# A chunked LSTM-like recurrence: products of the state's change, with the old states' products preloaded

### What is the reference?

```python
def step(carry, xs):
    h, c = carry
    xi_t, xf_t, xg_t, xo_t = xs          # x @ U + b, rows of 256
    i_t = sigmoid(xi_t + h @ V_i)
    g_t = tanh(xg_t + h @ V_c)
    o_t = sigmoid(xo_t + h @ V_o)
    c_new = h * c + i_t * g_t
    h_new = o_t * tanh(c_new)
    return ((h_new, c_new), h_new)
(_, _), hs = lax.scan(step, (h0, c0), (xi, xf, xg, xo))   # 2500 steps
```

### What does the change do?

The state is no longer split. Each round keeps its states in fp16 in rows (`rows_h`), contiguous over the chunks. From round 1 on, every step multiplies by the weights only the change of the state against the same step of the round before: VectorE forms `old - new` with a scan over pairs, rounded to fp16, and the weights are stored negated. The products of the old state, which are known ahead, are preloaded into the banks of the next step (`preload_old`): with `Vhi` alone in round 1, with `Vhi` and `Vlo` in the later rounds. Round 0 runs as coarse steps with one fp16 state. Round 1's coarse part falls away: all its 80 steps run in the new way. The gate inputs are kept as two fp16 parts, the second formed by VectorE in the gate input stage, and are preloaded by six fp16 products in place of three fp32 ones. On VectorE a step of rounds 1 to 3 has two scans, the fp32 store, the fp16 store of the row (behind a wait for the old row's products), and the negation of the old row. The first and last 8 steps of these rounds are written out, since the first takes its state from the neighbour chunk's column and the last preloads from it.

```diff
@@ rounds
-            steps(1, 0, COARSE, False)
-            steps(1, COARSE, L, True)
+            steps(1, 0, L, True)
@@ ScalarE, store_gates
-                    dest = xg[:, 0:L, b * CH + TC * s:b * CH + TC * s + TC].rearrange("p t c -> p c t")
-                    nc.scalar.activation(dest, ps[n % 4][:, 0:TW].rearrange("p (c t) -> p c t", c=TC),
+                    nc.scalar.activation(gate_columns(s, b, 0), ps[n % 4][:, 0:TW].rearrange("p (c t) -> p c t", c=TC),
...
@@ VectorE
+            def gate_rests(s):
+                for b in range(3 * KH):
+                    n = s * 3 * KH + b
+                    dve.wait_ge(S["g_stored"], n + 1)
+                    nc.vector.scalar_tensor_tensor(
+                        out=gate_columns(s, b, 1), in0=ps[n % 4][:, 0:TW].rearrange("p (c t) -> p c t", c=TC),
+                        scalar=gcol[:, b // KH, b % KH:b % KH + 1], in1=gate_columns(s, b, 0),
+                        op0=ALU.add, op1=ALU.subtract).then_inc(S["g_rest"], 1)
...
                         nc.vector.tensor_tensor_scan(pairs[:, new].rearrange("p n o -> p (n o)"),
...
-                        dve.wait_ge(S["tc_done"], n + (u + 1))
-                        nc.vector.tensor_tensor(h_hi[:, new], go, tc, ALU.mult) \
-                            .then_inc(S["hhi_done"], 1)
-                        nc.vector.tensor_tensor(h_new, kc(go), kc(tc), ALU.mult) \
-                            .then_inc(S["h_f32"], 1)
-                        dve.wait_ge(S["h_f32"], n + (u + 1))
-                        nc.vector.tensor_tensor(kc(h_lo[:, new]), h_new, kc(h_hi[:, new]), ALU.subtract) \
-                            .then_inc(S["hlo_done"], 1)
+                        if full:
+                            m = (r - 1) * L + j * UN
+                            nc.vector.tensor_scalar(old_h, kept, -1.0, None, ALU.mult).then_inc(S["old_set"], 1)
+                            dve.wait_ge(S["old_set"], m + (u + 1))
+                            dve.wait_ge(S["tc_done"], n + (u + 1))
+                            nc.vector.tensor_tensor_scan(news[:, new], factors_h.rearrange("p n o -> p (n o)"),
+                                                         terms_h.rearrange("p n o -> p (n o)"),
+                                                         0.0, ALU.mult, ALU.add).then_inc(S["new_done"], 1)
+                        else:
+                            dve.wait_ge(S["tc_done"], n + (u + 1))
+                            nc.vector.tensor_tensor(chunks(new_h[new], 1), go, tc, ALU.mult) \
+                                .then_inc(S["new_done"], 1)
+                        nc.vector.tensor_tensor(h_out, go, tc, ALU.mult).then_inc(S["h_f32"], 1)
+                        if full:
+                            dve.wait_ge(S["preloaded"], m + (u + 1))
+                        nc.vector.tensor_tensor(kept, go, tc, ALU.mult).then_inc(S["h_kept"], 1)
@@ TensorE
             def preload(u, t):
-                row = xg[:, ds(t, 1), :].rearrange("p t n -> p (t n)")
                 for g in range(3):
-                    nc.tensor.matmul(ps[2 * g + u % 2][:, 0:GW], ident[:, :], row[:, g * GW:(g + 1) * GW],
-                                     start=True, stop=False, skip_group_check=True)
+                    for q in range(2):
+                        part = xg[:, q, g * KH:(g + 1) * KH, :, ds(t, 1)].rearrange("p b c t -> p b (c t)")
+                        nc.tensor.matmul(ps[2 * g + u % 2][:, 0:GW].rearrange("p (b c) -> p b c", b=KH),
+                                         ident_h[:, :], part,
+                                         start=q == 0, stop=False, skip_group_check=True)
+            def preload_old(u, row, first, parts):
+                for b in range(3 * KH):
+                    bank, o = ps[b // KH * 2 + u % 2], b % KH * CH
+                    for k in range(KH):
+                        for w in parts:
+                            ins = nc.tensor.matmul(bank[:, o:o + CH], w[:, k, col(b)],
+                                                   rows_h[:, k, ds(row, 1), first:first + CH]
+                                                   .rearrange("p t c -> p (t c)"),
+                                                   start=False, stop=False, skip_group_check=True)
+                ins.then_inc(S["preloaded"], 1)
+            def step(r, j, u, full, shift=0, wrap=False):
...
+                pe.wait_ge(S["new_done"], n + (u + 1))
+                add(2)
+                add(3).then_inc(S["cg_done"], 1)
+                add(0)
+                add(1).then_inc(S["ci_done"], 1)
+                preload(u + 1, t)
+                pe.wait_ge(S["h_kept"], n + (u + 1))
+                add(4)
+                add(5).then_inc(S["co_done"], 1)
+                if full:
+                    low = isinstance(r, int) and r == 1 and not wrap
+                    parts = (Vhi,) if low else (Vhi, Vlo)
+                    if wrap:
+                        preload_old(u + 1, L, 0, parts)
+                    else:
+                        preload_old(u + 1, t, 1, parts)
```

More of the change, by code:

```diff
@@ L75, in graph_layer_kernel @@
     SKIP = UN
-    COARSE = 7 * UN
     TOL = 2.0 ** -15
@@ L106, in graph_layer_kernel @@
         ident = sb("ident", [P, P], F32)
+        ident_h = sb("ident_h", [P, P], FP16)
         ones_h = sb("ones_h", [P, P], FP16)
@@ L202, in graph_layer_kernel @@
         wd32 = Wd[:, :, :, :].rearrange("p a k n -> p (a k n)")
-        xg = at32[:, 0:(L + 1) * 3 * GW].rearrange("p (t n) -> p t n", t=L + 1)
         o1 = (L + 1) * 3 * GW
+        xg = at32[:, 0:o1].bitcast(FP16).rearrange("p (q b c t) -> p q b c t", q=2, b=3 * KH, c=CH)
         hist = at32[:, o1:o1 + KH * (CH * L + 1)].rearrange("p (k n) -> p k n", k=KH)
         assert o1 + KH * (CH * L + 1) <= NT * ND // 2
+        before = hist[:, :, 0:CH * L].rearrange("p k (c t) -> p k c t", t=L)
+        behind = hist[:, :, 1:CH * L + 1].rearrange("p k (c t) -> p k c t", t=L)
         Ucat = Wcat[:, :, :, :].rearrange("p a k n -> p (a k n)")[:, 0:KH * 3 * D] \
@@ L224, in graph_layer_kernel, with chunks @@
         h0 = st[:, 14 * GW:15 * GW]
-        tc = st[:, 5 * GW:6 * GW]
-        go = st[:, 6 * GW:7 * GW]
         diff = st[:, 9 * GW:11 * GW].rearrange("p (b k c) -> p b k c", b=2, k=KH)
         moved = st[:, 11 * GW:11 * GW + 2]
-        h_hi = st[:, 12 * GW:13 * GW].bitcast(FP16).rearrange("p (b n) -> p b n", b=2)
-        h_lo = st[:, 13 * GW:14 * GW].bitcast(FP16).rearrange("p (b n) -> p b n", b=2)
+        S2 = 2 * KH * (CH + 1)
+        o2 = 23 * GW + 2 * S2
+        factors_h = st[:, 23 * GW:23 * GW + S2].rearrange("p (n o) -> p n o", o=2)
+        terms_h = st[:, 23 * GW + S2:o2].rearrange("p (n o) -> p n o", o=2)
+        news = st[:, o2:o2 + S2].bitcast(FP16).rearrange("p (b n) -> p b n", b=2)
+        def chunks(ap, o, shift=0):
+            return ap.rearrange("p (k c) o -> p k c o", k=KH)[:, :, 1 - shift:CH + 1 - shift, o]
+        tc, go, old_h = chunks(factors_h, 1), chunks(terms_h, 0), chunks(terms_h, 1)
+        new_h = [news[:, b].rearrange("p (n o) -> p n o", o=2) for b in range(2)]
+        rows_h = st[:, o2 + S2:o2 + S2 + KH * (L + 1) * (CH + 1) // 2].bitcast(FP16) \
+            .rearrange("p (k t c) -> p k t c", k=KH, t=L + 1)
         names = """x_last_loaded wmix_loaded mixvec_loaded edges_loaded bias_loaded
@@ L238, in graph_layer_kernel @@
         att_done att_copied att_bn att_stats att_std att_rstd att_n att_added bf_added
-        raw_set dve_step first_ready less_done starts_sum start_lo start_ready row_hot edge_fields fields_done
-        inside_ready inside_sum counted_all place_ready owner_ready owner_hot pair_ready hot_ready counts_done counts_stored
+        raw_set dve_step less_done starts_sum start_ready row_hot edge_fields fields_done
+        inside_ready inside_sum counted_all owner_hot pair_ready hot_ready counts_done counts_stored
         cnt_done inv_a inv_done some_done
@@ L244, in graph_layer_kernel @@
         std2_done rstd2_done x2_bn x2_stat xn2_ready xt2_done xt2_copied
-        u_loaded v_loaded gb_loaded g_done g_stored g_wrap v_hi v_lo st_init
-        cg_done ci_done co_done gg_done gi_done go_done hc_done c_done tc_done hhi_done h_f32
-        hlo_done end_diff end_total end_max end_tr end_flag shift_c noted
+        u_loaded v_loaded gb_loaded g_done g_stored g_rest g_wrap ident_done v_hi v_lo st_init
+        cg_done ci_done co_done gi_done hc_done c_done tc_done new_done h_f32
+        old_set h_kept preloaded end_diff end_total end_max end_tr end_flag shift_c noted
         gen_cols gen_hots gen_used y_stored gen_iota_ready graph_flag
@@ L311, in graph_layer_kernel, with gate_columns @@
         TW = TC * L
+        def gate_columns(s, b, q):
+            return xg[:, q, b, TC * s:TC * s + TC, 0:L]
         def gate_input_order(transpose, gates):
@@ L586, in steps @@
                         act.wait_ge(S["cg_done"], n + (u + 1))
```

(139 more changed lines are left out.)

### What did one profiled run look like?

One profiled execution on the slowest core, in us unless ns is written; L12 is line 12 of the kernel. 1 busy time (PEld: TensorE's weight loads), 2 busy tenths in 40 slices (PEclk: granted clock), 3 DMA queues, 4 the chain that ended last, 5 costly groups with the idle time before them and its releaser, 6 DMA issues.

```text
span 1442.1 us, 35166 instructions
## 1 busy us (share of the span) xinstructions
PE 1319.2 (91%) x13103; PEld 991.4 (69%) x13103; DVE 788.1 (55%) x2408; ACT 453.2 (31%) x1661; POOL 23.9 (2%) x40
## 2 busy tenths in 40 slices
PE   4878886699999999999899999999999999999996
PEld 2445535544434444445568999999999999999995
DVE  5567699955241333215326666666555555555555
ACT  2223426600020012000474444444333333333331
POOL 1032000000000000000000000000000000000000
PEclk9988995599999999999995555555656665565566
DMA  6000000000000000000100000000000000000002
GB/s 189 1 1 1 1 15 1 1 1 0 8 8 0 0 1 0 0 0 0 44 1 0 0 0 1 0 0 1 1 1 0 0 0 0 2 0 0 0 0 72
DMA packets 14740, 12.71 MB, mean 9 GB/s; under 512 B 2169, under 2 KB 14429, under 8 KB 14685
## 3 DMA queue, kind: packets, MB, share of 16 engines
q1 hardware_dynamic: 14684, 11.99, 2.7%
HBM read 9.43 MB, written 2.56 MB: 8 GB/s over the span
## 4 chain that ended last, share of the span: by engine, by line
PE 71%; DVE 18%; ACT 6%; issue 3%; DMA 1%; DVEq 0%; SPq 0%; ACTq 0%
PE bank L1359 19%; PE bank L1303 18%; PE bank L1371 13%; PE bank L1118 10%; DVE rz L900 5%; PE bank L1347 4%; PE bank L1323 4%; DVE Yp L1046 4%; ACT Yp L596 2%; ACT Yp L587 2%; PE bank L1203 1%; DVE AT L1054 1%; DVE Yp L1052 1%; DVE Yp L1057 1%; ACT Yp L590 1%
## 5 line engine op out<-in xcount | busy, mean ns | idle before, releaser
L1359 PE MATMUL bank<-AT,ident 128*128 (+1 forms) x1878 | 443.2, 403 | 1.2 <-DVE AT L1026 1.2
L1359 PEld LDWEIGHTS bank<-AT,ident 128*128 128x128 f32 x1878 | 393.1, 304 | 1.7 <-DVE AT L1026 1.7
L1371 PE MATMUL bank<-Yp,rz 128*128 128x32 f16 x5952 | 296.0, 189 | 22.4 <-DVE Yp L1052 15.9
L1371 PEld LDWEIGHTS bank<-Yp,rz 128*128 128x128 f16 x5952 | 280.9, 107 | 38.2 <-DVE Yp L1052 23.6
L1303 PE MATMUL bank<-AT,Yp 128*128 (+2 forms) x1200 | 258.0, 376 | 2.4 <-DVE Yp L859 2.4
L1303 PEld LDWEIGHTS bank<-AT,Yp 128*128 (+1 forms) x1200 | 117.5, 98 | 144.3 <-issue 10.5
L1046 DVE TENSOR_TENSOR_SCAN Yp<-Yp 128x128 f32<-128x128 f32 x312 | 132.6, 425 | 140.6 <-ACT Yp L590 130.9
L1371 PE MATMUL bank<-Yp,Wd 128*128 128x32 f16 x2208 | 175.5, 186 | 0.0
L587 ACT ACTIVATE Yp<-bank 128x64 f32<-128x64 f32 x312 | 71.4, 229 | 316.2 <-PE bank L1371 316.2
L1371 PEld LDWEIGHTS bank<-Yp,Wd 128*128 128x128 f16 x2208 | 150.8, 106 | 0.0
L1118 PE MATMUL bank<-Wcat,hT 128*128 128x512 f32 (+1 forms) x320 | 124.9, 546 | 3.9 <-DVE X L867 3.9
(11 more groups left out here) (191 smaller groups left out, 1077.7 us busy)
## 6 DMA issues: line engine op xcount, KB each, us to landing
out<-X SPq DMA_DIRECT2D x4, 512.0 KB
X<-in_x SPq DMA_DIRECT2D x3, 640.0 KB, 5.8
Wcat<-in_L_gnn_Wf SPq DMA_DIRECT2D x4, 256.0 KB, 4.2
AT<-in_L_mix_Wqkv SPq DMA_DIRECT2D x1, 768.0 KB, 8.6
Wcat<-in_L_gnn_W SPq DMA_DIRECT2D x3, 256.0 KB, 5.1
Wd<-in_L_gnn_W SPq DMA_DIRECT2D x3, 256.0 KB, 5.7
AT<-in_src SPq DMA_DIRECT2D x1, 640.0 KB
AT<-in_dst SPq DMA_DIRECT2D x1, 640.0 KB
```

The lines of the kernel that those rows point to most:

```text
L1359: nc.tensor.matmul(ps[2 * g + u % 2][:, 0:GW], ident[:, :], row[:, g * GW:(g + 1) * GW], start=True, stop=False, skip_group_check=True)
L1371: ins = nc.tensor.matmul(bank[:, o:o + CH], w[:, k, col(b)], h[:, u % 2, k * CH:(k + 1) * CH], start=False, stop=last and k == KH - 1, ski ...
```

### How fast was the old version?

| | before |
|---|---|
| time, median of 3 (lowest to highest) | 1442.8 us (1439.8 to 1443.43) |
| the profiled execution's own time | 1443.77 us |
| its span in the profile | 1442.1 us |
| TensorE busy | 1319.2 us (91%) |
| VectorE busy | 788.1 us (55%) |
| ScalarE busy | 453.2 us (31%) |
| preload products (L1359) | 443.2 us |
| state products (L1371), `Vhi` and `Vlo` | 296.0 + 175.5 us |
| cell's scan (L1046) x312 | 132.6 us, 425 ns each |

### What happened to the run time?

The edit cost 17.9% of the run time.

The changed kernel takes 1698.46 us (median of 4 runs, 1698.0 to 1702.98) against 1441.3 us before (median of 4 runs; the table ahead of the prediction has three of them): a ratio of 1.1791, 95% interval 1.1762 to 1.1821. It is 257 us slower. The profiled execution has a span of 1696.7 us.

The account below looks back on a forecast made before the run. In the recurrence, TensorE's products and then a ScalarE and VectorE chain decide each step. 72 x 1.75 + 240 x 1.95 = 594 us, 68 below 662, gate input stage 0: 1377 us, range 1350 to 1415.

Parts of the forecast that it names:

- 72 coarse steps and 240 others: Recurrence after the change: 72 round 0 steps at 1.75 us and 240 at 1.95 us, 594 us, 68 less.
- the strongest that it named: Strongest way to slower: 30 dynamic-address products each need an unhidden 46 ns register operation; 2.7 us a step, kernel about 1,550 us.
- 1.95 us: Each of the 240 other steps: 1.75 us as in a coarse step, plus 0.2 as a scan replaces the multiplication.
- 1.75 for a coarse step: Round 0: the fp16 preload takes the longer coarse step from 1.93 down to 1.75 us, in 72 steps.
- all other work of TensorE, sized at 1.6 us at most, hides: In the 240 steps, 36 products and 6 of double width, at most 48 x 33 ns, run behind the chain.
- 12 of 33 ns: Product cost on TensorE: at most (1.42 - 0.23) / 36 = 33 ns, from a full step before; six preload products are double width.
- which the forecast had at 662: Recurrence before the change: 128 coarse steps at 1.84 us and 184 full ones at 2.32 us make 662 us.
- The scan in place of the multiplication: On the chain of the 240 steps, a 0.23 us multiplication becomes a scan of 0.42 us.
- The gate input stage was counted as 0: Gate input stage: gains fp16 rests on VectorE, but TensorE sets its pace; 0, with some 5 us either way.

### Why was the prediction wrong?

The forecast was 1377 us, faster by 64; measured were 1698 us, slower by 257. Three steps of it failed, and together they make the whole difference. The first is the largest; but without it the changed kernel would still be 36 us slower than the kernel before, and not 64 faster.

1. **The number of steps was taken as given. This is the main cause.** The sum was 72 coarse steps and 240 others, with four rounds. But the number of rounds depends on the data: another round runs while the end states still move by more than 2^-15. The trace after has 392 cell scans in place of 312. With the weights' rests (`Vlo`) put back into the old states' products of the second round alone, the scans are 312 and the kernel takes 1477.5 us; with the arithmetic of the change kept and only the bound doubled, 312 scans and 1479 us. So leaving the rests out of the second round costs one more round: 221 us of the 257. From the traces, 183 us of that lie between the last cell scan of round 3 and that of round 4 (80 steps of 2.24 us, and 4 us to enter the loop), and about 40 us are the way through the rest of the loop, nearly all of it 29 empty passes of 1.31 us each (43.6 us from VectorE's last copy to TensorE's transposes, against 4.0 us where the loop is skipped). The forecast named no danger of this kind; the strongest that it named was a different one.

2. **The step was mis-sized: 2.24 us in place of 1.95 us, and 1.98 in place of 1.75 for a coarse step.** The forecast counted that 8 products stand ahead of the cell's scan and that all other work of TensorE, sized at 1.6 us at most, hides. It overlooked the order on TensorE: the change puts the preload ahead of the output gate's four products, and ScalarE takes their sigmoid ahead of the cell's tanh. And it sized the six fp16 preload products as 12 of 33 ns, 0.40 us: they hold TensorE for 0.71 us in the middle of the chain, since their columns lie 162 bytes apart (with the columns side by side it was 0.29 us in steps without register operations). The recurrence without the additional round takes 680 us between its first and last cell scans, against 594 us forecast and 658 us in the kernel before, which the forecast had at 662. With the preload moved behind those products, and the rests put back in the second round, most coarse steps take the 1.75 us of the forecast, later ones 2.01 us at best and 2.1 on average, and the kernel takes 1429.6 us, 0.9914 of the kernel before. Even so TensorE's work of a step does not wholly hide: in the loop it lasts 2.1 us, with a wait of 0.22 us for the row's store in it. The granted clock, 0.5 of full speed in the changed kernel's steps against 0.57 to 0.65 in the full steps before, is not what makes them 2.24 us, since the steps of 2.01 us ran at 0.5 too. The scan in place of the multiplication was sized rightly: 433 ns against 425.

3. **The gate input stage was counted as 0.** The forecast held that TensorE sets that stage's pace. The first cell scan comes at 772.2 us with the rests put back in the second round, and at 761.3 before: 11 us. (In the changed kernel and the variants that store the inputs in the same way it came at 770.3 to 775.3, so 9 to 14 us.) VectorE now stands in the chain of that stage, in order: in the longest of TensorE's waits in the changed kernel, 3.2 us, a conversion of the weights (L1050) and the normalization behind it (L1024) hold up its transposes.

```profile
750.89 1.75 DVE L1050 SCALAR_TENSOR_TENSOR Wd<-rz 128x1536 f16<-128x1536 f32 x1
752.55 0.73 DVE L1024 TENSOR_SCALAR Yp<-X,stat,rstd 128x256 f32<-128x256 f32 x2
...
753.02 0.76 PE L1371 MATMUL bank<-ident,Yp 128*128 128x128 f32 x4 [3.20 <-DVE Yp L1024]
```

TensorE's waits for the normalization in the whole stage (us in all, times, longest), first in the changed kernel and then before:

```profile
PE bank L1371 <- DVE Yp L1024: 17.2, 11, 3.2
```

```profile
PE bank L1335 <- DVE Yp L1010: 3.1, 2, 2.8
```

That is 14 us more. With the rests put back the waits are 17.2 us too, and the stage's products take 14 us longer from the first to the last; the stage began 4 us earlier than in the kernel before, and why is open. No run took VectorE out of this stage, so this cause is read from the waits and not shown by a change.

The sum closes: 1377 + 221 (the round) + 86 (680 - 594) + 11 = 1695 us, against 1698 measured.

The danger that the forecast did name, a register operation of 46 ns for each of 30 products with a dynamic row, did not come about. Of the 30, 24 are the old states' products and six the preload's. In 100 us of the changed kernel's loop (1300 to 1400 us, 45 steps) the 1,080 products of old states have 90 register operations, two a step. The six of the preload do exist, but with columns 162 bytes apart they do not show: 0.71 us with them, and 0.72 in steps that are written out. With the columns side by side they do: 0.55 us against 0.29.

### What carries over to other kernels?

Where a loop ends on a test of the data, a cut in precision can cost a whole pass of it: count the iterations in the trace first, and see how far the tested value lies from its bound before a rest is left out. Work that is said to hide must also stand behind the chain's own work in its engine's order, and what another engine waits for must not stand behind it. A layout that is cheap to write can be dear to read, and the other way round; price both sides.

### What did the runs show of the hardware?

- TensorE reads 64 fp16 columns more slowly when they lie 162 bytes apart: six products took 0.72 us to the next product, and 0.29 us with the columns side by side, at the same granted clock, 0.5 of full speed (1.2 GHz). The Trainium skill, "Advanced Engine Details and Errata", section "SBUF Cachelines", says that SBUF has lines of 16 bytes and that an access pattern with another line for each access pays a penalty. These runs agree.
- Scattered fp16 stores are far slower on both engines: 320 columns with neighbours 384 bytes apart took 1.87 us on ScalarE and 1.77 us on VectorE, against 0.53 and 0.55 us where the neighbours along the steps lie side by side. The same store in fp32, 768 bytes apart, took ScalarE 0.81 us in the kernel before. The two engines stored at the same time in the slow case; how much of it is their contention was not tried.
- A pass through a loop whose body is skipped, with a load of a flag from SBUF and a branch, took VectorE 1.31 us, 29 times in a row.
- Products with a dynamic address did not take a register operation each: 1,080 products of old states had 90 of 46 to 60 ns in the loop, two a step, as many as a step has different rows to read (one for each half of the state); 270 preload products, each with an address of its own, had 266 of 46 ns.
